# TensorE's largest values, mix and turned output placed ahead of tokens and queries in a graph layer kernel

### What is the reference?

```python
xn = layernorm(x)
# graph attention
h = xn @ W.T + b
v = leaky_relu(a1[row] + a2[col]);  m = segment_max(v, row);  ev = exp(v - m[row])
gnn = segment_sum((ev / segment_sum(ev, row)[row])[:, None] * h[col], row)
# linear attention ("mix")
q, k = elu(xn @ wq + bq) + 1, elu(xn @ wk + bk) + 1;  v = xn @ wv + bv
mix = (q @ (k.T v) / (q . sum(k) + 1e-6)) @ wo + bo        # per head
x = x + gnn + mix
# slices
y = layernorm(x)
sw = softmax((y @ W_x @ W_slice + b_slice) / temp)          # per head, 64 slices
token = (sw.T @ (y @ W_fx)) / (sw.sum() + 1e-5)
out = x + (sw @ attention(token)) @ W_out + b_out
```

### What does the change do?

In `step` of TensorE, for all items but the last, the transpose of the largest values, the mix and the transpose of y are called right behind `spread_inverse`, and `tokens` and `queries` behind them. No instruction is added or taken away, and the other engines' lists stay as they are.

```diff
                         sum_edges(i, u, odd, GROUPS[4:])
                         turn_weights(i)
                         spread_inverse(i + 1)
+                        if ahead:
+                            turn_largest(i + 1)
+                        mix(i + 1)
+                        turn_y(i + 1, v)
                         tokens(i, u)
                         if ahead:
                             queries(i + 2, w, nv)
-                            turn_largest(i + 1)
-                        mix(i + 1)
-                        turn_y(i + 1, v)
```

### What did one profiled run look like?

The page is one execution under the profiler, slowest core; times in us unless marked ns, Lnnn a source line. Parts: engine busy times, 40 slices in busy tenths (PEclk is TensorE's granted clock), DMA queues, the critical chain, the costliest instruction groups (busy, mean ns, idle before and its releaser), DMA issues. The chain is left out here.

```text
span 2182.4 us, 27752 instructions
## 1 busy us (share of the span) xinstructions
PE 1426.5 (65%) x8271; PEld 1088.0 (50%) x8271; DVE 1181.3 (54%) x3604; ACT 832.4 (38%) x2465; POOL 1011.0 (46%) x1137
## 2 busy tenths in 40 slices
PE   5899994365575575665665665755755656556899
PEld 4677773154354453443443443544544534444577
DVE  8998881255454454454554554544544544445644
ACT  6555540244244343343443442442433434434400
POOL 3377676344544544544545545445445454353000
PEclk8999995587787786777877877777777778677999
DMA  8111214222322322322323223223223233231074
GB/s 190 47 52 52 66 50 110 57 79 64 95 76 69 93 72 73 90 69 81 85 63 90 78 67 95 70 73 95 71 74 90 63 84 78 68 90 52 17 215 145
DMA packets 112763, 177.24 MB, mean 81 GB/s; under 512 B 36107, under 2 KB 84678, under 8 KB 112614
## 3 DMA queue, kind: packets, MB, share of 16 engines
q0 software_dynamic: 43184, 109.96, 19.4%
q1 hardware_dynamic: 52963, 44.64, 7.5%
q10 hardware_dynamic: 16466, 20.88, 2.8%
HBM read 139.74 MB, written 35.65 MB: 80 GB/s over the span
## 5 line engine op out<-in xcount | busy, mean ns | idle before, releaser
L1219 POOL DMA_INDIRECT big<-node_table,rest x825 | 786.1, 953 | 239.6 <-issue 226.7
L1311 PE MATMUL psum<-big 128*125 128x257 f32 x1700 | 392.8, 386 | 0.4 <-ACT big L1519 0.4
L1311 PEld LDWEIGHTS psum<-big 128*125 128x125 f32 x1700 | 316.0, 191 | 53.9 <-ACT big L1519 0.5
L1217 POOL TENSOR_TENSOR rest<-rest 1x1 f32<-1x1 f32 x100 | 20.5, 205 | 613.7 <-PE psum L1311 588.4
L1474 ACT COPY big<-psum 128x250 f32<-128x250 f32 x52 | 19.1, 368 | 690.4 <-remote 674.4
L1468 ACT ACTIVATE rest<-big,rest 128x125 f32<-128x125 bf16 x850 | 266.8, 488 | 0.0
L1330 PE MATMUL psum<-rest 65*125 65x512 bf16 x52 | 34.6, 666 | 322.1 <-ACT big L1474 276.6
L1297 PE MATMUL psum<-rest,big 125*128 125x6 bf16 x850 | 29.6, 167 | 292.7 <-issue 256.2
L1332 PE MATMUL psum<-rest,big 128*125 128x512 f32 x208 | 181.7, 1027 | 0.0
L1297 PEld LDWEIGHTS psum<-rest,big 125*128 125x128 bf16 x850 | 26.5, 103 | 303.2 <-issue 265.3
L1330 PEld LDWEIGHTS psum<-rest 65*125 65x125 bf16 x52 | 9.1, 176 | 326.6 <-ACT big L1474 280.5
(11 more groups left out here) (439 smaller groups left out, 2931.3 us busy)
## 6 DMA issues: line engine op xcount, KB each, us to landing
big<-node_table,rest POOLq DMA_INDIRECT x825
slice_weights<-rest ACTq DMA_DIRECT2D x51, 252.0 KB
big<-slice_weights SPq DMA_DIRECT2D x50, 252.0 KB, 3.8
node_table<-big SPq DMA_DIRECT2D x50, 126.0 KB
normalised_turned<-big SPq DMA_DIRECT2D x50, 125.0 KB
rest<-normalised_turned SPq DMA_DIRECT2D x50, 125.0 KB
out_dram<-rest ACTq DMA_DIRECT2D x50, 125.0 KB
X<-in_x_dram SPq DMA_DIRECT2D x5, 1120.0 KB
```

The costliest lines, as they stand in the source:

```text
L1219: pool.indirect_dma_start(Gt[:, u, q * TW:(q + 1) * TW], None, table, bass.IndirectOffsetOnAxis(ap=item[:, u, 2 * q:2 * q + 1], axis=0)).t ...
L1311: mm = pe.matmul(bank[bAgg][0:R, 0:D + 1], P[:, u, q, :], Gt[:, at, q * TW:q * TW + D + 1], start=q == 0, stop=q == Q - 1)
```

### How fast was the old version?

| what | value |
|---|---|
| the profiled execution's own time, its span | 2184.2 us, 2182.4 us |
| mean granted clock of TensorE | 0.796 of full |
| busy: TensorE, its weight loads, VectorE, ScalarE, GpSimd | 1426.5, 1088.0, 1181.3, 832.4, 1011.0 us |
| gathers (GpSimd L1219) | 825, mean 953 ns each, idle 239.6 us ahead of them in all |
| GpSimd L1217, idle ahead of it | 613.7 us, 588.4 of it ended by TensorE's sums L1311 |
| ScalarE L1474 (copy of turned y), idle ahead of it | 690.4 us over 52 |
| VectorE L1831 and L1700, idle ahead of them | 253.3 us over 50, 233.2 us over 51 |

### Did it help?

The kernel now needs 2.2% more time.

The changed kernel takes 2232.97 us (median of 8 runs, 2229.60 to 2234.58), the kernel before 2184.78 us in the same comparison. The ratio is 1.0217, 95% interval 1.0199 to 1.0235: slower by 48 us.

A forecast was written before the change was run, and what follows sets the result against it. The prediction took a stretch of late TensorE results, held while gathers run, to bound an item of about 33 us. A gain of 0.5 us over about 45 items, 23 us, gave 2162 us, range 2070 to 2270.

The forecast's parts named there:

- Results are held while gathers run and come free shortly after the last is issued.: TensorE's results beside GpSimd's gathers: free about 1.3 us after the last gather is issued, then 9.5 us to the next gathers.
- TensorE's wait for the scaled queries, up to 1.8 us, is hidden.: TensorE ahead of the mix: idling up to 1.8 us, formerly filled by the tokens, should be hidden inside the held stretch.
- What can be won is behind the release: the copy of turned y no longer stands ahead of the logits, 0.5 us an item.: Between release and logits: y's copy (0.37 us) and its wake-up drop out, gaining 0.5 us an item.
- the cold clock: TensorE at the edge sums: if part of the logits runs earlier, its clock is cold for the sums; no size given.
- The strongest way to the other side: the mix stays held and tokens and queries stand behind it, 3 us an item, 2320 us.: TensorE ahead of the next spread: mix held until gathers end, tokens and queries behind it; 45 times 3 us, 2320 us.
- The hold might end early once the maxima start sooner.: TensorE's held stretch: it might end early for all results, which could give several microseconds an item; no separate chance given.
- About 5.5 us of TensorE work is placed in another order.: TensorE's list in each item: the change takes nothing away and only reorders about 5.5 us of work.

### Why was the prediction wrong?

The prediction was 2162 us, faster by 0.5 us an item; the kernel takes 2233 us, slower by 0.8 us an item. The main cause: the change puts the query projection last in TensorE's list, so its result comes out of a crawling queue only when GpSimd has issued its gathers (23.61 us into an item, 15.42 before), and VectorE, which takes its own list in order, then has to do the query work (0.60 us) and the mix's addition (0.48 us) before it reads the spread (the maxima spread to the edges). In none of 46 items did it have to wait for the spread after that; in the kernel before it waited in 35. The spread is used 0.57 us later for it. With the projection moved ahead of the mix and all else left as the change has it, the kernel took 2184.57 us, ratio 0.9992 to the kernel before. In that run the mix and the turned y are held again and the edge sums are warm again (4.02 us from the first one to the next item, 5.27 in the changed kernel, 3.95 before), so it shows that the order of these pieces carries the loss; the share of the queries alone rests on the run with the projection cut down, told below.

- *Results are held while gathers run and come free shortly after the last is issued.* Right as a reading, and it held in every run: the spread is used 2.9 to 3.7 us after the last issue (turned y, in the kernel before, is copied 1.7 us after it on average; the forecast said 1.3). But "held" was taken as a gate. With 26 extra matmuls put where the record showed TensorE idle, 6 of their 52 records started in the 7 us before the release and 46 in the 8.7 us after it: TensorE works on, slowly. What comes first in the list gets out, and what comes last waits for the end.
- *TensorE's wait for the scaled queries, up to 1.8 us, is hidden.* Right for the items beside gathers: with the tokens put back ahead of the mix, the period went only from 34.16 to 34.01 us. It was overlooked for the last two items, which run beside no gathers: there the changed kernel lost 4.5 us, and with the tokens back ahead of the mix they were regained.
- *What can be won is behind the release: the copy of turned y no longer stands ahead of the logits, 0.5 us an item.* **This is the step that failed.** The copy did come early (11.00 us in place of 22.64), and from the spread's use to the first edge sum 1.1 us was saved (5.47 to 4.38). Two things ate it. The sums now start at the low clock (granted 0.50), as the logits no longer run between the release and the sums: from the first sum to the next item 5.27 us in place of 3.95, so 1.3 us lost; with the extra matmuls run there instead it was 3.80. The prediction named the cold clock and gave it no price. And it followed only the results that the change moves forward; it never asked what VectorE does with the one that the change leaves behind. That is the 0.57 us by which the spread is used later, and it decides the sign.
- *The strongest way to the other side: the mix stays held and tokens and queries stand behind it, 3 us an item, 2320 us.* The right kind of argument with the wrong piece. The mix wasn't held at all once it stood ahead of tokens and queries; the queries were. The price was the VectorE work behind them, 0.57 us an item, not TensorE's own 3 us.
- *The hold might end early once the maxima start sooner.* It doesn't: with the largest values alone moved ahead, VectorE read them 8.3 us into the item in place of 13.5, and the kernel took 2185.83 us, ratio 1.0009.
- *About 5.5 us of TensorE work is placed in another order.* By the durations in the trace it is 5.0 us (tokens 1.98, queries 1.05, largest values 0.28, mix 0.28 and 1.03, turned y 0.38). The forecast didn't rest on it.

How the two costs share the 0.78 us: with the query projection cut to one small matmul in the changed order, the sums stay as cold (5.24 us) and the period is 33.36 us against 33.38 before. So the cold sums and the earlier logits nearly cancel, and the queries' late coming makes the difference. (That run also takes work out of TensorE's queue, which may bring its spread sooner by itself; how much of the 0.57 us that is, no run shows.)

8 us of the 49 between the two profiles lie behind the loop, where the change moved nothing. They come with a stretch of low granted clock, here over 20 us that begin some 30 us behind the last mark of the loop, first the changed kernel, then the one before (busy time of the engines, then clock, DMA share and GB/s):

```profile
2122.00:2142.00 20.00, 17.83 (x70) 10.97 (x69) 5.15 (x10) 4.16 (x8) 0.00 (x0) 0.57 0.83 227
```

```profile
2081.00:2101.00 20.00, 17.83 (x105) 13.28 (x106) 8.93 (x20) 3.96 (x8) 0.00 (x0) 1.00 0.80 232
```

It isn't the queries' place that brings it: the profile with the queries ahead of the mix has it too (0.58, and 138.7 us in this stage in place of 131.4). All six profiled kernels whose mix and turned y stand ahead of the tokens or the queries have this low stretch and take 138.7 to 140.3 us there; the two in which mix and turned y stand last, the kernel before and the one with only the largest values moved, have the full clock and take 131.4 and 131.9 us. So these 8 us go with that order, by one profile of each kernel. Why the clock falls there is open.

### What carries over to other kernels?

When an engine's results come late in a stretch, list every result that it owes there and what its reader has to do with each; moving one forward moves another back, and the last one sets what the reader still has to do when the stretch ends. Put last the result that no other engine waits for in that stretch (here the tokens; that order took back the whole loss, though it brought no gain over the kernel before), and first those that open work on another engine. If work that ran ahead of a long piece of matmuls is moved away, price the clock of that piece at both levels from rows that the trace has.

### What did the runs show of the hardware?

- TensorE crawls while GpSimd issues indirect gathers: with extra matmuls in its list, they were recorded at about one in 1.2 us, against one in 0.19 us after the gathers. The bytes aren't the reason: at 13 GB/s in place of 109 the release came at the same time (23.56 and 23.61 us into the item). The first item beside no gathers took 21.2 us, against 33.4 us for one with them. The Trainium skill, "SBUF — State Buffer", "SBUF: two separate sides", says that TensorE, ScalarE and a dedicated pair of VectorE's ports never wait on anyone at the SBUF. No run here shows at which place TensorE is slowed; that it is slowed beside GpSimd's gathers is measured.
- It doesn't start with the gathers. In the changed kernel turned y, recorded 9.3 us into the item, came out within 1.7 us (copied at 11.0 us), and the mix, recorded ahead of it at 7.6 us, with it at the latest; the queries, recorded at 12.3 us, took 11 us. With the queries ahead of the mix they were recorded at 5.7 us and used by 12.6 us, and then the mix was late (recorded at 7.7 us, used at 18.8). What sets the onset was not tried.
- The recorded starts of matmuls can run more than 10 us ahead of the results (queries 1036.54 us, used at 1048.48). The sign of it in a trace is a reader that waits long for "remote" with the matmul long recorded.
